# Prologue of a four-layer decoder kernel: constants and small weights from numpy tables, GpSimd scales two weight quarters, statistics and copies reordered

## The edit

- Numpy lays out on the host: `small` (w, u, w_std, w_rec), `eye`, `fixed` (selectors `pick`, `gsel`, `cmat`, `bmat`, the gate columns and the biases, float32), `fixed_half` (identity, strict triangle, both masks, 16 bit) and `gate_rows` (Wi and Wf). Four small transfers become one, 24 transfers of gate weights and two of biases become one and a part of `fixed`; `eye`, `fixed` and `fixed_half` are new transfers. `ct` is now issued behind `Wa`, `wp` behind the tables.
- GpSimd builds no masks or selectors any more. It scales quarter 3 as before and now also quarter 2, in step 0; VectorE no longer scales quarter 2 behind step 0.
- VectorE leaves out some waits between independent instructions of the tables and takes the first statistics (`bn_stats`) ahead of the decay tables.
- ScalarE splits quarters 1 and 2 and makes the high v weights behind the copy `vT`, and makes the high p weights in step 1 behind its `vT` copy instead of behind step 0.

```diff
-                sp.dma_start(wch[:, :], w.rearrange("(k p) -> p k", p=P), allow_slow_non_contiguous=True).then_inc(small_loaded, 16)
...
+                sp.dma_start(small_t[:, :], small).then_inc(small_loaded, 16)
                 sp.dma_start(xt[:, :], x[0]).then_inc(x_loaded, 16)
-                sp.dma_start(ct[:, :], ctx_in[0]).then_inc(ctx_loaded, 16)
                 for k in range(KC):
                     sp.dma_start(wa[k], wa_v[:, k, :]).then_inc(wa_loaded, 16)
+                sp.dma_start(ident[:, :], eye).then_inc(ident_loaded, 16)
+                sp.dma_start(ct[:, :], ctx_in[0]).then_inc(ctx_loaded, 16)
+                sp.dma_start(wg[:, :, :, :], gate_rows).then_inc(wg_loaded, 16)
+                sp.dma_start(half_t[:, :].bitcast(U16), fixed_half).then_inc(wg_loaded, 16)
+                sp.dma_start(fixed_t[:, :], fixed).then_inc(wg_loaded, 16)
                 sp.dma_start(wp[:, :, :], Wp.rearrange("(k p) n -> p k n", p=P)).then_inc(wp_loaded, 16)
-                for a, (W_, c0) in enumerate([(Wi, 0), (Wf, H)]):
...
@@ GpSimd
-                def put(t, value, base, pattern):
-                def spreads(heads):
-                def first_constants():
-                def other_constants():
...
-                first_constants()
                 pool.wait_ge(scales_ready, 1)
                 pool.wait_ge(wa_loaded, 16 * KC)
-                scale_rows(pool, 3, 2, pool_step).then_inc(rows_scaled_pool, 1)
+                done(scale_rows(pool, 3, 2, pool_step))
+                pool.sem_inc(rows_scaled_pool, 1)
...
                         weigh_cc().then_inc(weigh_cc_ready, 1)
                         weigh_gg().then_inc(weigh_gg_ready, 1)
+                    if at == 0:
+                        scale_rows(pool, 2, 2, pool_step).then_inc(rows_scaled_pool, 1)
...
                 pool.sem_inc(wts_scaled, 1)
-                other_constants()
                 step(1, active(1), at=1)
@@ ScalarE
                     if at == 0:
                         split_rows(3, rows_scaled_pool, rows_split_pool)
                         split_rows(0, rows_scaled, rows_split)
-                        split_rows(1, rows_scaled, rows_split)
-                        high_v_weights()
...
                     if on(0):
                         vT_copy().then_inc(vT_copy_ready, 1)
+                    if at == 0:
+                        split_rows(1, rows_scaled, rows_split)
+                        split_rows(2, rows_scaled_pool, rows_split)
+                        high_v_weights()
+                    if at == 1:
+                        high_p_weights()
...
                 step(0, active(0), at=0)
-                split_rows(2, rows_scaled, rows_split)
-                high_p_weights()
                 step(1, active(1), at=1)
@@ TensorE
+                pe.wait_ge(ident_loaded, 16)
...
-                        pe.wait_ge(rest_ready, 1)
@@ VectorE
+                dve.wait_ge(x_loaded, 16)
+                done(dve.bn_stats(st[0][:, :], xt[:, :]))
+                dve.bn_aggr(mv[0][:, :], st[0][:, :]).then_inc(moments0_ready, 1)
                 dve.wait_ge(scale_parts, 1)
                 for k in range(KC):
-                    dve.tensor_scalar(dtab[:, k, :], onesf[:, :], decay[:, k:k + 1], None, ALU.mult).then_inc(dve_step, 1)
-                    dve.wait_ge(dve_step, 1)
+                    a = dve.tensor_scalar(dtab[:, k, :], onesf[:, :], decay[:, k:k + 1], None, ALU.mult)
+                done(a)
...
                 step(0, active(0), at=0)
-                scale_rows(dve, 2, 0, dve_step).then_inc(rows_scaled, 1)
                 dve.wait_ge(rows_split, 1)
                 low_rows(dve, 2).then_inc(wts_scaled, 1)
```

More of the change, by code:

```diff
@@ L9 @@
 U32 = mybir.dt.uint32
+U16 = mybir.dt.uint16
 ALU = mybir.AluOpType
@@ L18, with build @@
 U_CAP = 70.0
-def build(nc, x, ctx_in, w, u, Wa, Wp, w_std, w_rec, Wi, bi, Wf, bf, ln_scale, gate_w, w_gate, w_up,
-          w_down, out, NB=None, NE=None):
+def build(nc, x, ctx_in, small, eye, fixed, fixed_half, gate_rows, Wa, Wp, ln_scale, gate_w, w_gate, w_up, w_down, out,
+          NB=None, NE=None):
     B, T, D = x.shape
-    H = w_std.shape[0]
+    H = (small.shape[1] - 2 * (D // P)) // 2
     R = 8
@@ L91, in once @@
                 return ctx.enter_context(nc.semaphore(name))
-            identb = sb("identb", [P, P], BF16)
             onesf = sb("onesf", [P, P])
+            fixed_t = sb("fixed_t", [P, fixed.shape[1]])
+            half_t = sb("half_t", [P, fixed_half.shape[1]], BF16)
+            small_t = sb("small_t", [P, small.shape[1]])
+            over = sb("over", [P, H])
+            wch, uch = small_t[:, 0:KC], small_t[:, KC:2 * KC]
+            hs_ = small_t[:, 2 * KC:2 * KC + 2 * H].rearrange("p (n h) -> p n h", n=2)
+            PICK, GSEL, CMAT, BMAT = 4 * P, 6 * P, 7 * P, 7 * P + 4 * (DH + 1)
+            pick = fixed_t[:, 0:PICK].rearrange("p (c t) -> p c t", c=4)
+            gsel = fixed_t[:, PICK:GSEL].rearrange("p (n t) -> p n t", n=2)
+            cmat = fixed_t[:, GSEL:CMAT]
+            bmat = fixed_t[:, CMAT:BMAT].rearrange("p (r e) -> p r e", r=4)
+            lmul, ladd, nmul, nadd, gbias = [fixed_t[:, BMAT + n:BMAT + n + 1] for n in range(5)]
+            hot = fixed_t[:, BMAT + 5:BMAT + 9]
+            identb, ustrict = half_t[:, 0:P], half_t[:, P:2 * P]
+            mask_ts = half_t[:, 2 * P:6 * P].rearrange("p (a t) -> p a t", a=4)
+            mask_st = half_t[:, 6 * P:10 * P].rearrange("p (a t) -> p a t", a=4)
             onesb = sb("onesb", [P, P], BF16)
[L97 to L100, removed]
             steps = sb("steps", [P, T])
@@ L104, in build @@
             nshift = sb("nshift", [P, 1])
-            wch = sb("wch", [P, KC])
-            uch = sb("uch", [P, KC])
             wpos = sb("wpos", [P, KC])
@@ L114, in build @@
             zc = sb("zc", [P, KC, T])
-            hs_ = sb("hs_", [P, 3, H])
             srl = sb("srl", [P, 4, H])
@@ L125, in build @@
             wpl = sb("wpl", [P, KC, D], F16)
[L126 to L133, removed]
+            wg = sb("wg", [P, 3, KC, 2 * H])
             lnsc = sb("lnsc", [P, D])
@@ L164, in build @@
             nmT = sb("nmT", [P, T])
-            pick = sb("pick", [P, 4, P])
             lsum = sb("lsum", [P, 4 * T])
@@ L179, in build @@
             vc = sb("vc", [P, H, DH])
-            cmat = sb("cmat", [P, P])
-            bmat = sb("bmat", [P, 4, DH + 1])
             gates_part = sb("gates_part", [P, T])
@@ L251, in build @@
             ident_ready = once("ident_ready")
-            rest_ready = once("rest_ready")
+            ident_loaded = once("ident_loaded")
             tabs_ready = once("tabs_ready")
@@ L258, in build @@
             wts_scaled = once("wts_scaled")
-            masks_ready = once("masks_ready")
             zeros_ready = once("zeros_ready")
@@ L464, in _ @@
                     sp.dma_start(wa[k], wa_v[:, k, :]).then_inc(wa_loaded, 16)
-                sp.dma_start(wp[:, :, :], Wp.rearrange("(k p) n -> p k n", p=P)).then_inc(wp_loaded, 16)
-                for a, (W_, c0) in enumerate([(Wi, 0), (Wf, H)]):
[L468 to L476, removed]
+                sp.dma_start(ident[:, :], eye).then_inc(ident_loaded, 16)
[3 more added lines that the diff above has]
+                sp.dma_start(fixed_t[:, :], fixed).then_inc(wg_loaded, 16)
+                sp.dma_start(wp[:, :, :], Wp.rearrange("(k p) n -> p k n", p=P)).then_inc(wp_loaded, 16)
                 sp.dma_start(lnsc[:, :], ln_scale.partition_broadcast(P)).then_inc(wg_loaded, 16)
@@ L544, in _ @@
                 pool.memset(nshift[:, :], -K_SHIFT)
[L545 to L548, removed]
+                done(pool.iota(steps[:, :], pattern=[[1, T]], base=0, channel_multiplier=0,
+                               allow_small_or_imprecise_dtypes=True))
                 pool.sem_inc(const_ready, 2)
-                put(ident[:, :], 1.0, 0, [[-1, P]])
+                pool.memset(onesb[:, :], 1.0)
                 pool.memset(selacc[:, :], 0.0)
@@ L807, in _ @@
                 act.sem_inc(tab_parts, -1)
-                act.activation(decay[:, :], wneg[:, :], ACT.Exp)
+                act.activation(decay[:, :], wneg[:, :], ACT.Exp).then_inc(scale_parts, 1)
                 for k in range(KC):
@@ L815, in _ @@
                 act.sem_inc(tab_parts, -1)
-                act.activation(srl[:, 0:2, :], hs_[:, 0:2, :], ACT.Ln).then_inc(act_step, 1)
+                act.activation(srl[:, 0:2, :], hs_, ACT.Ln).then_inc(act_step, 1)
                 act.wait_ge(act_step, 1)
@@ L1205, in _ @@
                 pe.sem_inc(ident_ready, -1)
+                pe.wait_ge(ident_loaded, 16)
+                pe.sem_inc(ident_loaded, -16)
                 def turn(bank, src):
@@ L1481, in step @@
                         scores_turned()
-                    if at == 1:
-                        pe.wait_ge(rest_ready, 1)
-                        pe.sem_inc(rest_ready, -1)
                     if on(1):
@@ L1553, in _ @@
```

(141 more changed lines are left out.)

7 lines of the change are left out of this document (removed).

## The program it belongs to

```python
x = x + wkv(w, u, layernorm(x), ctx)                 # decayed running sums over the tokens
x = x + attention(layernorm(x), Wa, Wp, w_std, w_rec)
#   Wb = Wa * concat(sqrt(w_std) rows .., ones, sqrt(w_rec) ..); causal softmax, 16 heads of 32; y @ Wp
x = x + mlstm(layernorm(x), ctx, ctx, Wi, bi, Wf, bf, ln_scale)
#   gates = concat(q, k, v) @ Wi + bi, ... @ Wf + bf; cumulated log forget gates, causal mask, head norm
x = x + moe(layernorm(x), gate_w, w_gate, w_up, w_down)   # 32 experts, 8 of them per token
```

## The kernel as it stood

| | |
|---|---|
| Median of 3 runs | 2318.93 us (2317.33 to 2320.57) |
| The profiled execution: its own time | 2320.17 us |
| Its span | 2318.3 us |
| PE busy (TensorE matmul) | 2003.8 us, 86% |
| DVE busy (VectorE) | 1576.7 us, 68% |
| POOL busy (GpSimd) | 1562.5 us, 67% |
| ACT busy (ScalarE) | 1203.5 us, 52% |
| TensorE in 0 to 50 us of the span | 4.11 us busy of 50 |
| GpSimd in 0 to 70 us of the span | 47.62 us busy of 70 |
| Granted TensorE clock, mean | 0.954 |

### Profiler output for the unedited kernel

The page is one execution under the profiler, slowest core; times in us unless marked ns, Lnnn a source line. Parts: engine busy times, 40 slices in busy tenths (PEclk is TensorE's granted clock), DMA queues, the critical chain, the costliest instruction groups (busy, mean ns, idle before and its releaser), DMA issues. The chain is left out here.

```text
span 2318.3 us, 66744 instructions
## 1 busy us (share of the span) xinstructions
PE 2003.8 (86%) x22199; PEld 1462.5 (63%) x22232; DVE 1576.7 (68%) x3230; ACT 1203.5 (52%) x3018; POOL 1562.5 (67%) x1776
## 2 busy tenths in 40 slices
PE   1799898998989989898608999999999999999986
PEld 1576666666666666666405677676776767676665
DVE  6687777777777777776415666666766666666664
ACT  3466565655656555555414444455555455544543
POOL 6237667766766766766567776777776777776764
PEclk9999999999999999999759999999999999999998
DMA  3111010111001001001016887877787887887775
GB/s 100 38 39 34 28 36 27 32 32 32 28 32 36 27 27 36 27 29 42 20 38 147 166 174 148 171 171 165 167 170 155 175 173 170 164 176 141 172 141 83
DMA packets 140174, 218.54 MB, mean 94 GB/s; under 512 B 32688, under 2 KB 65584, under 8 KB 140080
## 3 DMA queue, kind: packets, MB, share of 16 engines
q0 software_dynamic: 73472, 139.82, 31.6%
q1 hardware_dynamic: 62000, 69.24, 9.7%
q10 hardware_dynamic: 4608, 8.39, 1.0%
HBM read 132.14 MB, written 96.73 MB: 99 GB/s over the span
## 5 line engine op out<-in xcount | busy, mean ns | idle before, releaser
L2171 POOL DMA_INDIRECT out_dram<-y,m_add x300 | 499.2, 1664 | 220.4 <-POOLq L2179 155.8
L2321 PE MATMUL ps<-xh,wh 128*128 128x256 f16 (+1 forms) x1752 | 381.2, 267 | 6.0 <-PEq L2333 4.0
L2322 PE MATMUL ps<-xh,wl 128*128 128x256 f16 (+1 forms) x1752 | 380.9, 267 | 0.0
L630 POOL DMA_INDIRECT slot_scratch<-pair,slots x256 | 297.2, 1161 | 70.2 <-issue 58.1
L2163 POOL DMA_INDIRECT xg<-z_scratch,slot_t x260 | 263.8, 1014 | 86.0 <-issue 82.1
L2402 ACT ACTIVATE y<-ps,wts_now 128x512 f32<-128x512 f32 x294 | 185.5, 682 | 149.8 <-ACTq L2401 112.4
L2326 PE MATMUL ps<-xl,wh 128*128 128x256 f16 (+1 forms) x1752 | 228.7, 267 | 3.1 <-PEq L2337 3.1
L2476 DVE SCALAR_TENSOR_TENSOR hx<-ps,s 64x256 f16<-64x256 f32 x146 | 62.1, 426 | 231.2 <-issue 139.4
L2321 PEld LDWEIGHTS ps<-xh,wh 128*128 128x128 f16 x1752 | 171.7, 98 | 54.7 <-issue 26.7
L2418 ACT ACTIVATE xh<-ps 128x512 f16<-128x512 f32 x146 | 87.2, 597 | 220.4 <-ACTq L2417 188.8
L2322 PEld LDWEIGHTS ps<-xh,wl 128*128 128x128 f16 x1752 | 171.8, 98 | 28.7 <-issue 0.8
(11 more groups left out here) (349 smaller groups left out, 5179.9 us busy)
## 6 DMA issues: line engine op xcount, KB each, us to landing
wst<-in_L_ffn_w_gate_dram SPq DMA_DIRECT2D x32, 384.0 KB
wst<-in_L_ffn_w_up_dram SPq DMA_DIRECT2D x32, 384.0 KB
xt<-in_x_dram SPq DMA_DIRECT2D x32, 256.0 KB
ct<-in_ctx_dram SPq DMA_DIRECT2D x32, 256.0 KB, 2.6
out_dram<-x SPq DMA_DIRECT2D x32, 256.0 KB, 2.1
z_scratch<-zn ACTq DMA_DIRECT2D x32, 256.0 KB
wdst<-in_L_ffn_w_down_dram SPq DMA_DIRECT2D x32, 256.0 KB
out_dram<-y,m_add POOLq DMA_INDIRECT x300
```

The source lines that it names most:

```text
L630: pool.indirect_dma_start(out=slot_d[:, :], out_offset=bass.IndirectOffsetOnAxis(ap=slots[:, k:k + 1], axis=0), in_=pair[:, k, :], in_offs ...
L2171: pool.indirect_dma_start(out=acc_d[:, :], out_offset=bass.IndirectOffsetOnAxis(ap=m_add[:, k, h:h + 1], axis=0), in_=y[:, k, h, :], in_of ...
L2321: pe.matmul(ps[:, dst, 0:cols], wh[:, j, k, c0:c0 + P], xh[:, k, 0:cols], start=(k == 0), stop=False)
L2322: pe.matmul(ps[:, dst, 0:cols], wl[:, j, k, c0:c0 + P], xh[:, k, 0:cols], start=False, stop=False)
```

## Measured

Change in run time: -1.1%.

The changed kernel takes 2297.99 us (median of 10 runs, 2283.86 to 2307.40) beside 2322.08 us for the kernel before (10 runs, 2317.33 to 2328.40). The ratio is 0.9888, 95% interval 0.9864 to 0.9912: faster by 24 us, where 12.7 us were forecast.

What follows compares the result with a forecast made beforehand. The prediction took a prologue chain across GpSimd, VectorE and ScalarE as setting the time there, with TensorE mostly waiting. Gains of 7, 3.7 and 2 us summed to 12.7 us, so 2306.3 us, range 2300 to 2314 us.

Steps and rivals of the forecast that it cites:

- Without the masks the scaling waits for the landing alone: Prologue, GpSimd's scaling of the last quarter of Wa: start at an estimated 12.5 us instead of 20.28, some 7.5 us earlier.
- I count 7 us for this part: Prologue up to adding the past weights: earlier scaling, less GpSimd's extra quarter 2, partly fitting in idle time; 7 us gained.
- That gives 3.7 us: VectorE behind step 0: its quarter 2 work from 45.17 to 50.17 us shrinks to 1.23 us, a gain of 3.7 us.
- I count 2 us: Step 1: GpSimd weighs the context without other selectors ahead, so VectorE's row maximum waits for scores alone; 2 us gained.
- The sum of the parts, 12.7 us: Whole kernel: the three prologue gains, 7, 3.7 and 2 us, together 12.7 us, giving 2306.3 us.
- the whole pipeline behind them should start earlier, since the loop and the experts are untouched: Loop and experts: whatever the first attention products start earlier in the prologue, everything behind them starts earlier; forecast gain 12.7 us.
- a faster landing: Prologue, the range's fast end: all three parts come in full and the transfer lands faster, giving 2300 us.
- a loop that gets longer: Loop, from moved tables or another pipeline order: 0.6 us more in 26 passes, 15.6 us, 2321.9 us; slower overall: chance 0.03.

## Looking back

### Why the prediction was half right

The main cause of the measured outcome: about half of the 24 us is the shorter prologue, the other half arises in the loop, which the diff does not touch. There each pass in which TensorE's clock falls once to 1.2 GHz takes about 34.0 us and a pass in which it does not takes 31.2 to 32.4 us (the last pass and one other, 33.7 us, aside), and the changed kernel has fewer passes of the first kind: 23 of 27 in its profile against 26. The milestone is VectorE's row maximum in the attention stage, one for each of the 32 sequences: in the two profiles 12.0 us are won by the fifth of them, 8.7 between it and the last, and 0.6 behind that. That the part outside the prologue is real and has nothing to do with an earlier start was shown by delaying the changed kernel by 12 us with memsets ahead of everything: its first row maximum came at 68.7 us as in the kernel before, and it was still 8.0 us faster than that kernel on the same chip (interval 5 to 11 us), at a mean granted clock of 0.9585 against 0.9561.

The prediction point by point:

- "Without the masks the scaling waits for the landing alone", which was put at 12.5 us instead of 20.28: right. GpSimd began on quarter 3 at 12.21 us, when `Wa` had landed.
- "I count 7 us for this part", up to where GpSimd adds the past weights to the running sum `cc` for the first sequence: 5.6 us (33.12 to 27.57 us). The start itself moved by more than was counted, 8.1 us (from 20.28 to the estimated 12.5 us are 7.8, not 7.5). The size was off because GpSimd took longer than before: quarter 3 held it for 5.9 us (12.21 to 18.11) instead of 4.9, its first 128x384 scaling for 1.20 us instead of 0.83, and quarter 2, counted at 4.9 us, held it for 6.7 us (20.84 to 27.57 us), the two last additions for 2.01 us instead of 0.91. In these stretches VectorE works with two inputs beside it; that this is the reason was not tested. VectorE's own 128x384 scaling took 0.56 us ahead of GpSimd's and 1.14 to 1.18 us beside it in the kernel before. The Trainium skill, in GPSIMD Engine Reference, section Specifications, says that GpSimd's memory interfaces are shared with VectorE, with contention when a VectorE instruction has two inputs in SBUF, the memory on the chip that both read; the trace agrees with it, by these durations.
- "That gives 3.7 us", for scaling quarter 2 on GpSimd instead of on VectorE behind step 0: the stretch there did shrink, from 5.0 to 1.2 us. But with this one move undone in a shortened kernel (8 sequences, 4 experts), the time from GpSimd's first scaling to the first row maximum was 44.1 us against 43.9. So the move is worth nothing that can be told by that point (two full traces of the changed kernel took 43.7 and 43.8 us); what it wins behind step 0 it costs inside it.
- "I count 2 us", for GpSimd free of the second batch of selectors: 2.9 us. The first attention products gained 9.8 us (46.08 instead of 55.84 us), the row maximum behind them 12.7 us. The maximum now does wait for the scores alone: they end at 55.80 us and it begins at 55.98.
- The sum of the parts, 12.7 us, is what the first row maximum shows, and 12.0 us are left of it from the second on. That it fits to the tenth is luck: the three stretches gave 5.6, 4.2 and 2.9 us where 7, 3.7 and 2 were counted. With the reorderings undone and the tables kept, 7 us of it remained, and the kernel was 11.8 us faster than before where the whole change was 21.6 us faster on the same chip.
- The step that failed is "the whole pipeline behind them should start earlier, since the loop and the experts are untouched", which took the passes' length as fixed. In the two profiles the untouched stretch from the fifth to the last row maximum took 919.5 us before and 910.8 us after. The profile before held the warning: the loop's pass lengths there run from 32.4 to 35.0 us for the same instructions, and the granted clock falls in nearly every one of them. With each pass at 34 us, or at 31 to 32 us without a drop, four to seven passes more of the short kind are as large as all that the diff does. The range ended at a faster landing and left that side out; a loop that gets longer was named as the danger, one that gets shorter was not.

What sets the number of drops can be followed part of the way. In the second trace of the kernel before, the drop falls 15.8 us behind the row maximum in one pass and, since drops come 34.13 us apart and the most passes are 34.0 to 34.1 us long, somewhat later in each; it went from 16.3 to 17.1 us within ten passes. Once it has reached 17.1 to 17.5 us the next is left out in several traces, and behind that it comes again at 15.7 to 16.1. The shorter the passes, the sooner they get there; passes with a drop averaged 33.98 us in the changed kernel's second trace against 34.08 in that of the kernel before, but a chip apart, and on the slower chips the two kernels differ less (34.05 against 34.12 and 34.08). What only the changed kernel shows is three passes of its two undelayed traces in which the 32 matmuls of queries and keys took 1.17 us instead of 3 us; none of these three had a drop, and each took 31.2 us. Outside the two undelayed traces of the changed kernel no pass of a full trace had them in less than 2.29 us.

Why these matmuls sometimes have no gaps stays open. The gaps alone don't decide: the kernel before had them, 3.1 us in all, in its one pass without a drop, which took 32.4 us. The new places of the tables make little of it: the kernel before with its tables at those places was 0.08% faster, within its interval. The time at which the loop begins is not it either, by the delayed run. Loads of instructions are not it: the DMA queues that carry them are still from 240 to 1060 us in all seven full traces. The code's own place in memory, or the transfers of the prologue, could be; neither was tried. A trace of the kernel before on a faster chip was not taken.

The Trainium skill, in TensorE: Matmul & The Clock Gate, section HAM oscillation, describes a kernel that loses the clock again in each of its tiles by a wait that recurs. The drop in 21 to 26 of 27 passes here recurs in the same way, though behind short gaps and not one long wait, and the page would have put the loop's part among the risks. The same page says in section What's actually happening that what decides on the clock runs freely and doesn't start anew with a kernel, so that one kernel differs from run to run. The traces agree: the two of the kernel before have a drop in the pass behind the fifth row maximum in the one and none in the other. The 10 runs of the changed kernel spread from 2283.9 to 2307.4 us, and the one with the lowest mean clock, 0.954, took the longest.

### What to carry to other kernels

Before a small gain in a prologue is forecast, look at whether the loop behind it runs at one length: where its passes alternate between two lengths with the granted clock, a change of some microseconds may move the time by more than it removes, and the range must hold that on both sides (here it was seen on one). Constants that an idle-looking engine builds are free only while nobody waits for that engine: numpy tables, landed behind the large weights, took 7 us off here. Moving work between engines is worth what the next meeting point shows, not what leaves the first engine. And two traces are compared from an event that both wait for: a landing that came 2 us later in one of them looked like the gain of a move.

### What the runs showed of the hardware

- In the loop the clock of TensorE fell to 1.2 GHz for 3.4 us at a time, the next drop 34.1 us behind the last, or 64.9 us, once 99.0 us, where one was left out. Ahead of the drop in the pass shown TensorE was idle in short gaps (0.2 to 0.5 us each) for some 3 us; the same gaps stand in passes without a drop.
- A pass took 34.0 us with gaps and drop, 31.6 to 32.4 us with the gaps alone, and 31.2 us with neither. As an estimate from that, a loop with neither would save up to 2.8 us in each of some 23 passes, 64 us: more than twice what this change brought.
- The same transfers of `Wa`, issued at the same time, let GpSimd begin at 11.98 to 12.21 us in three traces of the changed code and at 13.97 us in a fourth.
- The kernel before took 2308.3, 2310.3, 2321.7 and 2322.1 us on different chips. From the last row maximum to the end, the traces took 1205 to 1206 us on the two faster ones and 1213 to 1218 us on the others.
